# Patch embedding, attention and a quantised MLP on eight cores: the first loads in halves, one scale per block, a folded bias, split gate/up banks, and another order of steps

## The chip, the cores and the metric

One Trainium2 chip, eight cores. The batch of 32 images is divided among them, so each core computes four images with all the weights and never talks to another core. The metric is the device time of the slowest core in microseconds (us). A core has five engines that run side by side, each with its own queue: PE (TensorE, matmuls and transposes into PSUM, with PEld for its weight loads), DVE (VectorE), ACT (ScalarE), POOL (GpSimd, which cannot read PSUM) and SP, which here issues every DMA.

## What is computed

```python
h = einsum('bnp,dp->bnd', patches(x), W) + b        # 196 patches of 768 pixels -> 256
h = concatenate([h, txt], axis=1)                   # + 128 text rows: T = 324
h = h + attention(layernorm(h))                     # 16 heads of 16, causal, biases bq bk bv bo
h = h + ffn(layernorm(h))

attention: q, k, v = x @ Wq + bq, x @ Wk + bk, x @ Wv + bv
           y = softmax(mask(q k^T / 4)) @ v;  return y @ Wo + bo

ffn: fp4_linear(silu(fp4_linear(x, w_gate)) * fp4_linear(x, w_up), w_down)     # 256 -> 704 -> 256
fp4_linear(x, w) = fp4(x) @ fp4(w).T
fp4(x): blocks of 16: scale = max(max|x| / 6, 1e-12); nearest of 0 .5 1 1.5 2 3 4 6 to x / scale, times scale
```

## The kernel before

Each engine walks a list of steps written out as a table (`PE_ORDER`, `DVE_ORDER`, `ACT_ORDER`, `POOL_ORDER`, `SP_ORDER`), and a step waits on semaphores for the steps of other engines that it needs. `PE_ORDER` also names the PSUM banks (of eight) that a step writes; a step that takes over a bank waits until its previous content was read (`claim`, `freed`). Nothing is reordered when the kernel runs: a step that waits holds everything behind it in its engine's list. A step is named by a kind and numbers: image `i`, half or part, or tile `t`.

**fp32 products.** An fp32 operand is split in a rounded part (`_hi`, made by ACT or DVE) and the rest (`_lo`, a subtraction, `take_lo`), and `product` issues three matmuls, hi*hi, hi*lo and lo*hi (lines 89 to 91 of the profile).

**Start.** SP loads image 0's pixels (`patches`, tensor `region`, 588 KB), the embedding weights in two halves (`wtok`, kept in `qst`, 2 x 384 KB), image 1's pixels, `btok`, text rows, `wqk`, `wv`, `wo` with their biases, then pixels of images 2 and 3 (steps `patches in`) and the first MLP weights (`w in`). ACT rounds the pixels, POOL subtracts (`patches lo`), DVE rounds and subtracts `wtok`. PE warms up with 17 transposes, then runs `tok` (36 matmuls an image, in two steps of 18 that each take both halves of the 768 pixels). `h0` on DVE adds `btok` and takes the layernorm's statistics, `root` on POOL the inverse root, `xn` on ACT the normalised rows; `xnT` on PE turns them, ACT and DVE split them again, and `qk` and `v` are products on PE. ACT's list has image 2's pixels (`("patches", 2)`) ahead of `("xn", 0)`.

**Attention.** q and k are split in three bf16 parts (`part 1` on ACT, `rest` and `last` on POOL) and stacked by twelve DMAs an image (`stack`) into `qst`/`kst`. `max` on PE computes scores for the row maxima, DVE reduces them; POOL and PE bring the maxima (`neg`) into the stack by DMA; `exp` computes scores again, transposed and with the maximum subtracted, ACT exponentiates them, POOL masks them, `attend` multiplies them with v, and `turn`, `turnback` and `proj` bring the result through Wo. The v bias is added on DVE (line 940, twelve additions); `h0b` on POOL adds `bo` to the residual. `kst`'s constant rows are filled by two DVE memsets (line 887).

**MLP.** Weights come in eight pieces (`w scale`, `w y`, `w sq`, `w t`, `w q`, `w out`, then `wturn`). Tokens go in eleven tiles of up to 128 rows: 0 to 7 from images 0 to 2 by way of DRAM (`x2 store`, `xq in`), 8 to 10 from image 3. Quantising takes, per tile, `m scale` on DVE (line 873 maximum, 875 `m_long` = scale a little enlarged, 876 `m_scale` = plain scale, 878 reciprocal of `m_long`), `m y` on POOL (590), `m sq` on ACT (1213, 1215), `m t` on POOL (594), `m q` on DVE (1036), `m out` on POOL (601, 603, times `m_scale`). `gu` computes gate and up of a tile in three chunks of columns in three banks that it claims together; `silu` (ACT 1206) and `h` (DVE 1059) each treat the three chunks in one step; `hT` turns the quantised rows, `dn` multiplies with w_down (line 1413), and DVE adds the residual (1075).

## Time and profile before

| | |
|---|---|
| median of 3 runs | 250.33 us (250.25 to 250.35) |
| span of the profiled execution (slowest core) | 248.2 us |
| spans of the eight cores | 245.3 to 248.2 us |
| PE / PEld busy | 218.5 / 183.9 us |
| DVE busy | 205.7 us |
| POOL busy | 181.5 us |
| ACT busy | 146.6 us |

The span runs from the first to the last instruction of the slowest core; the median run is 2.1 us longer than it. Matmuls overlap, so PE's busy time is a union of overlapping records and says little on small gaps. No engine alone fills the span, so what counts is which wait ends last in each stretch, read from the stretches, the timelines of each engine and the chain of waits.

### The profile page before, as it was taken

The page shows a single profiled execution, that of the slowest core. Times are in us where ns is not written, and L with a number is a line of the kernel's source. Part 1 is how long each engine was busy: PE and PEld are TensorE (multiplying, and loading weights), DVE is VectorE, ACT ScalarE, POOL GpSimd, SP SyncE. Part 2 cuts the span into 40 slices and gives each one's busy share as a digit, 9 for nine tenths or more (in the row PEclk, how much of TensorE's full clock was granted, in tenths as well). Part 3 has the DMA queues.
Part 4 walks back from the last instruction along what each step waited for, and adds up shares of the span by engine and source line. Part 5 has one row for each costly group of instructions (what it writes and reads, how often), then busy time and mean ns, then how long its engine had stood idle before and what let it go on. Part 6 is the DMA issues. An engine that isn't in the chain of part 4 may idle for free.

```text
span 248.2 us, 5588 instructions; the slowest of 8 cores (245.3 to 248.2 us)
## 1 busy us (share of the span) xinstructions
PE 218.5 (88%) x1892; PEld 183.9 (74%) x1892; DVE 205.7 (83%) x408; ACT 146.6 (59%) x295; POOL 181.5 (73%) x245
## 2 busy tenths in 40 slices
PE   4494799989899998999999899999699997899984
PEld 4394799957766785788677568877587877699883
DVE  3781958999867999979999978787999998878882
ACT  2413667373799694777566799565555654553730
POOL 4853998874489997799868883879848789777500
PEclk9999589999999999999999999999999999999999
DMA  6996007537002670027400130300510002011002
GB/s 161 273 286 225 6 0 225 145 112 212 2 5 85 168 198 10 3 58 214 154 23 5 56 100 1 98 21 0 173 63 14 21 3 63 0 45 42 0 34 90
DMA packets 16886, 21.07 MB, mean 85 GB/s; under 512 B 2460, under 2 KB 14812, under 8 KB 16860
## 3 DMA queue, kind: packets, MB, share of 16 engines
q1 hardware_dynamic: 16860, 20.73, 28.1%
q8 instruction: 16, 0.26, 0.4%
q14 instruction: 10, 0.08, 0.1%
HBM read 9.32 MB, written 3.32 MB: 51 GB/s over the span
## 4 chain that ended last, share of the span: by engine, by line
PE 36%; DVE 17%; POOL 15%; ACT 10%; issue 8%; SPq 6%; DMA 6%; POOLq 0%; DVEq 0%; ACTq 0%
PE psum L89 5%; DMA region<-in_xT 5%; PE psum L91 5%; PE psum L90 5%; PE psum L1337 5%; PE psum L1268 5%; POOL region L590 3%; PE psum L1413 3%; POOL h L594 3%; PE psum L1251 3%; DVE region L1036 3%; PE psum L1230 3%; SPq L653 2%; ACT probs L1156 2%; DVE maxima L951 2%
## 5 line engine op out<-in xcount | busy, mean ns | idle before, releaser
L951 DVE TENSOR_REDUCE maxima<-psum 128x2 f32<-128x648 f32 (+2 forms) x56 | 45.3, 845 | 5.9 <-PE psum L1251 3.0
L1156 ACT ACTIVATE probs<-psum 128x648 f32<-128x648 f32 (+2 forms) x64 | 39.9, 657 | 10.3 <-PE psum L1268 9.7
L826 POOL TENSOR_SCALAR_AFFINE_SELECT probs<-probs 128x256 f32<-128x256 f32 (+2 forms) x64 | 31.4, 515 | 5.1 <-ACT probs L1156 4.7
L89 PE MATMUL psum<-gate_up,rounded 128*128 128x512 f32 (+3 forms) x90 | 32.4, 360 | 2.2 <-DVE rounded L84 1.7
L1096 ACT ACTIVATE rounded<-psum 128x384 fp32r<-128x384 f32 (+2 forms) x49 | 20.3, 447 | 23.3 <-PE psum L1230 23.2
L91 PE MATMUL psum<-gate_up,rounded 128*128 128x512 f32 (+3 forms) x90 | 31.4, 349 | 0.0
L90 PE MATMUL psum<-gate_up,rounded 128*128 128x512 f32 (+3 forms) x90 | 31.3, 348 | 0.0
L1251 PE MATMUL psum<-kst,qst 96*128 96x324 bf16 (+2 forms) x192 | 29.1, 249 | 0.6 <-ACT parts L1133 0.5
L1241 PE MATMUL psum<-mask_qk,identb 128*128 128x128 bf16 (+2 forms) x112 | 25.9, 245 | 1.6 <-DVE maxima L951 0.7
L89 PE MATMUL psum<-rounded 128*128 128x324 f32 (+2 forms) x80 | 25.6, 320 | 1.4 <-DVE rounded L80 1.2
L1268 PE MATMUL psum<-qst,kst 99*68 99x68 bf16 (+2 forms) x192 | 24.1, 249 | 1.5 <-DVE maxima L951 0.5
L1413 PE MATMUL psum<-rounded 128*128 128x256 f32 x187 | 24.5, 285 | 0.9 <-DVE rounded L84 0.8
L1413 PEld LDWEIGHTS psum<-rounded 128*128 128x128 f32 x187 | 23.1, 189 | 2.0 <-DVE rounded L84 1.6
L91 PE MATMUL psum<-rounded 128*128 128x324 f32 (+2 forms) x80 | 23.6, 295 | 0.0
L90 PE MATMUL psum<-rounded 128*128 128x324 f32 (+2 forms) x80 | 23.6, 295 | 0.0
L594 POOL TENSOR_TENSOR h<-region 128x704 f32<-128x704 f32 x10 | 17.5, 1747 | 5.1 <-ACT region L1215 5.1
L89 PEld LDWEIGHTS psum<-gate_up,rounded 128*128 128x128 f32 (+1 forms) x90 | 16.3, 181 | 5.0 <-issue 1.4
L590 POOL TENSOR_TENSOR region<-region,m_inv 128x704 f32<-128x704 f32 x10 | 15.4, 1545 | 5.7 <-DVE m_inv L878 4.3
L1337 PE MATMUL psum<-probs,vblk 128*32 128x324 f32 (+2 forms) x384 | 19.3, 333 | 0.4
L84 DVE SCALAR_TENSOR_TENSOR rounded<-psum,rounded 128x384 fp32r<-128x384 f32 (+4 forms) x39 | 18.0, 484 | 1.0 <-ACT rounded L1096 0.8
L1251 PEld LDWEIGHTS psum<-kst,qst 96*128 96x128 bf16 (+1 forms) x192 | 15.7, 103 | 4.0 <-ACT parts L1133 0.7
L1337 PEld LDWEIGHTS psum<-probs,vblk 128*32 128x32 f32 (+1 forms) x384 | 11.3, 110 | 9.2 <-issue 3.8
(139 smaller groups left out, 588.0 us busy)
## 6 DMA issues: line engine op xcount, KB each, us to landing
qst<-parts SPq DMA_DIRECT2D x24, 162.0 KB, 2.9
kst<-parts SPq DMA_DIRECT2D x24, 162.0 KB, 2.9
region<-in_xT SPq DMA_DIRECT2D x4, 588.0 KB, 9.5
region<-in_w_mlp SPq DMA_DIRECT2D x5, 256.0 KB, 2.7
region<-xq_dram SPq DMA_DIRECT2D x7, 128.0 KB, 2.0
region<-h_dram SPq DMA_DIRECT2D x7, 128.0 KB, 2.1
out_rows<-region SPq DMA_DIRECT2D x7, 128.0 KB, 1.7
qst<-in_w_tok SPq DMA_DIRECT2D x2, 384.0 KB, 7.0
```

The lines of the kernel that those rows point to most:

```text
L89: pe.matmul(dst, a[0], b[0], start=start, stop=False)
L90: pe.matmul(dst, a[0], b[1], start=False, stop=False)
L91: return pe.matmul(dst, a[1], b[0], start=False, stop=stop)
L594: eng.tensor_tensor(m_sum, m_addend[t % 2], m_y[t % 2], ALU.add).then_inc(done, 1)
L826: pool.affine_select(out=at, in_=at, compare_op=ALU.is_ge, fill=0.0, base=0, pattern=[[0, nh], [1, rows]], channel_multiplier=-1).then_inc ...
L951: dve.tensor_reduce(maxima[half][0:rows, c, at:at + nh].rearrange("p (a h) -> p a h", a=2), src, AX.X, ALU.max).then_inc(max_done.sem, 1)
L1156: act.activation(dst, pair(step)[0:rows, 0:banks, 0:nh // banks * w], ACT.Exp, scale=SCALE).then_inc(exp_done.sem, 1)
L1241: return pe.matmul(to[0:rows, a, 0:per * w].rearrange("p (h w) -> p h w", w=w)[:, :, q0:w], identb[0:rows, 0:rows], mask_qk[0:rows, 0:rows ...
L1251: ins = pe.matmul(to[0:rows, a, x * w:(x + 1) * w], qst[i % 2][0:ROWS, h, q0:w], kst[i % 2][0:ROWS, h, 0:w], start=x == 0 and not mask_fir ...
L1268: ins = pe.matmul(to[0:rows, a, x * w:(x + 1) * w], kst[i % 2][0:ROWS + NPART, h, slice(*KEYS[kc])], qst[i % 2][0:ROWS + NPART, h, KEYS[kc ...
L1337: ins = pe.matmul(bank(step)[VW * x:VW * (x + 1), KEYS[kc][0]:T], vblk[i % 2][0:rows, kc, h * VS:h * VS + VW], probs[0:rows, group(i, q), ...
L1413: ins = pe.matmul(to, a[:, i, :], w[:, i, :], start=i == 0 and w is wd_hi and a is hi, stop=i == FULL and a is lo)
```

## The change

- **First loads.** Pixels of image 0 and `wtok` come in halves, alternating (pixels half 0, weights half 0, pixels half 1, weights half 1). A new step `first` replaces `patches 0` and the two `wtok` steps: ACT rounds both, DVE does both subtractions, and PE runs `first` half by half over both token blocks (banks 0 and 1 at once) in place of `tok 0`. The `kst` memsets go from DVE to POOL, ahead of its list.
- **Later loads.** `wo`, `bo` and the text of images 2 and 3 become steps in `SP_ORDER`, behind `w in 0` and image 2's pixels.
- **Bias of v.** Softmax rows sum to one, so bv @ Wo is added to `bo` once: DVE makes and splits a broadcast `bv` (now 1 KB), PE runs six matmuls (`bias`), DVE adds (`bo`). `v` is then a plain copy, and moves from DVE to ACT.
- **One scale.** The second scale (line 876) goes; outputs are multiplied by `long`, and the sign flip of the turned operands takes the factor -1/LONG in place of -1.
- **Gate/up.** `gu`, `silu` and `h` are steps per chunk, with one bank each. All eight banks are open to every step.
- **Order.** All five tables are other ones.

```diff
+TURN = -1.0 / LONG
-    return dve.scalar_tensor_tensor(lo, x, -1.0, hi.bitcast(F32), ALU.mult, ALU.subtract)
+    return dve.scalar_tensor_tensor(lo, x, TURN, hi.bitcast(F32), ALU.mult, ALU.subtract)
...
-        load_patches(0)
         for k, at in enumerate(PIXEL_HALVES):
+            sp.dma_start(patches[0][:, at], xT[0][:, at]).then_inc(first_in[k], 16)
             sp.dma_start(wtok[:, at, :], w_tok[:, at, :]).then_inc(wtok_in[k], 16)
-        load_patches(1)
         sp.dma_start(btok[:], b_tok).then_inc(btok_in, 16)
         load_text(0)
-        load_text(1)
+        load_patches(1)
...
+        for k in kst:
+            under = k[ROWS:P, :, :].rearrange("p h t -> p (h t)").bitcast(F32)
+            pool.memset(under, MINUS_ONES).then_inc(kst_made, 1)
...
             dve.tensor_scalar(long, amax, LONG / 6.0, SCALE_MIN * LONG, ALU.mult, ALU.max).then_inc(long_done[which], 1)
-            dve.tensor_scalar(scale, amax, 1.0 / 6.0, SCALE_MIN, ALU.mult, ALU.max)
...
+            if kind == "first":
                 k = of[0]
                 at = PIXEL_HALVES[k]
-                dve.wait_ge(wtok_in[k], 16)
-                dve.tensor_copy(wtok_hi[:, at], wtok[:, at]).then_inc(wtok_hi_done, 1)
-                dve.wait_ge(wtok_hi_done, nth(wtok_split, k) + 1)
-                take_lo(dve, wtok_lo[:, at], wtok[:, at], wtok_hi[:, at]).then_inc(wtok_split.sem, 1)
+                dve.wait_ge(*first_hi_done.by(k, part=0))
+                take_lo(dve, patches_lo[0][:, at], patches[0][:, at], patches_hi[0][:, at]).then_inc(first_split.sem, 1)
+                dve.wait_ge(*first_hi_done.by(k, part=1))
+                take_lo(dve, wtok_lo[:, at], wtok[:, at], wtok_hi[:, at]).then_inc(first_split.sem, 1)
...
+            elif kind == "bo":
+                dve.wait_ge(bo_in, 16)
+                dve.wait_ge(*bias_ready.by())
+                dve.tensor_tensor(bo[:], bank(("bias",))[:, 0:D], bo[:], ALU.add).then_inc(bo_done.sem, 1)
...
+            elif kind == "first":
+                k = of[0]
+                at = PIXEL_HALVES[k]
+                act.wait_ge(first_in[k], 16)
+                act.activation(patches_hi[0][:, at], patches[0][:, at], ACT.Copy).then_inc(first_hi_done.sem, 1)
+                act.wait_ge(wtok_in[k], 16)
+                act.activation(wtok_hi[:, at], wtok[:, at], ACT.Copy).then_inc(first_hi_done.sem, 1)
...
+            elif kind == "v":
...
+                act.activation(to, bank(step)[0:rows, 0:D].rearrange("p (h d) -> p h d", d=HD),
+                               ACT.Copy).then_inc(v_done.sem, 1)
...
             elif kind == "silu":
-                t = of[0]
+                t, c = of
+                w = GU[c]
...
+                act.wait_ge(*gu_ready.by(t, c))
+                act.activation(m_silu[t % 2][:, GU_AT[c]:GU_AT[c] + w], bank(("gu", t, c))[:, 0:w],
+                               ACT.Silu).then_inc(silu_done.sem, 1)
```

Three places show what the tables move. At the start of ACT's list (`region` is pixels or an MLP weight piece, `rounded` and `gate_up` hold split operands), before:

```order
L1110 ACT_TABLE_LOAD
L1110 ACTIVATE gate_up<-region 128x588 x2
L1110 ACTIVATE rounded<-region 128x588 x2
L1103 ACTIVATE rounded<-qst0 128x1024
L1103 ACTIVATE rounded<-qst1 128x512 x2
L1110 ACTIVATE gate_up<-region 128x588 x2
L1118 ACTIVATE xn<-h0_0,xshift,rstd 128x256 x3
L1096 ACTIVATE rounded<-psum 128x324 x2
L1110 ACTIVATE rounded<-region 128x588 x2
L1185 ACTIVATE region<-region 128x704
L1132 ACTIVATE qkf<-psum,bqk 128x324
```

And after the change:

```order
L1126 ACTIVATE gate_up<-region 128x588
L1128 ACTIVATE gate_up<-qst0 128x768
L1137 ACTIVATE rounded<-region 128x588 x2
L1121 ACTIVATE rounded<-qst0 128x1024
L1121 ACTIVATE rounded<-qst1 128x512
L1145 ACTIVATE xn<-h0_0,xshift,rstd 128x256 x3
L1114 ACTIVATE rounded<-psum 128x324 x2
L1137 ACTIVATE gate_up<-region 128x588 x2
L1224 ACTIVATE region<-region 128x704
L1171 ACTIVATE qkf<-psum,bqk 128x324
```

The rounding of image 2's pixels now stands behind `xn 0` and `xnT 0`, and one of the two 128x512 weight roundings (`wo`) goes further back.

On POOL, the list behind its constants, before:

```order
L744 MEMSET maxima 128x24 x2
L80 TENSOR_TENSOR gate_up<-region,gate_up 128x588 x2
L768 MEMSET vblk 128x861 x2
L771 MEMSET vblk 128x3x16 x2
L80 TENSOR_TENSOR rounded<-region,rounded 128x588 x2
L750 TENSOR_TENSOR vareps<-meanvar,eps 128x3
```

And after:

```order
L761 MEMSET maxima 128x24 x2
L765 MEMSET kst 32x2592 x2
L789 MEMSET vblk 128x861 x2
L792 MEMSET vblk 128x3x16 x2
L81 TENSOR_TENSOR rounded<-region,rounded 128x588 x2
L771 TENSOR_TENSOR vareps<-meanvar,eps 128x3
```

Image 0's two subtractions left POOL, the two memsets of `kst` came.

On ACT between attention and MLP (`probs` is an exponential, `region<-psum` a silu, `attT` and `x2n` belong to attention's output and the second layernorm), before:

```order
L1156 ACTIVATE probs<-psum 68x272
L1096 ACTIVATE rounded<-psum 128x256
L1156 ACTIVATE probs<-psum 128x648
L1163 ACTIVATE attT<-psum 128x324
L1206 ACT_TABLE_LOAD
L1206 ACTIVATE region<-psum 128x256 x2
L1206 ACTIVATE region<-psum 128x192
```

And after, the rows at the same place (two further loads stand behind them, one ahead of the next `probs` and one ahead of the silus of tiles 2 and 3):

```order
L1217 ACTIVATE x_sq<-x2n 128x768
L1245 ACT_TABLE_LOAD
L1245 ACTIVATE region<-psum 128x192 x2
L1245 ACTIVATE region<-psum 128x256
L1195 ACT_TABLE_LOAD
L1195 ACTIVATE probs<-psum 128x648
L1195 ACTIVATE probs<-psum 68x272
L1245 ACT_TABLE_LOAD
L1245 ACTIVATE region<-psum 128x256 x3
L1184 ACTIVATE negturned<-psum 72x128
```

Silus of tiles 0 and 1 moved in between exponentials of image 3, and the table loads went from two in the whole list to six. On PE the second half of image 3's `max`, its `neg` and half of its `exp` steps stand behind the gate/up products of tiles 0 and 1, and on DVE the last two reductions of maxima stand among the products `h` of these tiles:

```order
L1077 TENSOR_TENSOR region<-region,psum 128x192 x2
L1077 TENSOR_TENSOR region<-region,psum 128x256
L969 TENSOR_REDUCE maxima<-psum 128x4 x2
L1077 TENSOR_TENSOR region<-region,psum 128x256 x2
L894 TENSOR_REDUCE m_amax<-region 128x44
L896 TENSOR_SCALAR m_long<-m_amax 128x44
L898 RECIPROCAL m_inv<-m_long 128x44
```

Before, the first of those products stood 28 rows behind the last reduction of maxima.

## Rows read from the trace of the kernel before

**Rows 1.** Span and granted TensorE clock of the slowest core, view of cores.

```profile
core 6: 248.2 us, clock 0.984
```

**Rows 2.** Stretches: length, busy time of each engine (xinstructions), granted clock, DMA.

```profile
0.00:29.00 29.00, 17.31 (x102) 16.55 (x103) 17.48 (x32) 10.09 (x17) 17.54 (x35) 0.94 0.68 204
29.00:50.00 21.00, 21.00 (x159) 20.64 (x157) 16.62 (x45) 12.97 (x30) 18.57 (x19) 0.92 0.38 109
50.00:140.00 90.00, 84.61 (x948) 64.63 (x948) 81.65 (x140) 62.55 (x126) 72.33 (x115) 1.00 0.30 86
140.00:154.00 14.00, 12.99 (x140) 10.01 (x139) 11.43 (x30) 13.35 (x28) 8.73 (x17) 1.00 0.21 68
154.00:170.00 16.00, 16.00 (x114) 12.83 (x113) 12.83 (x28) 10.37 (x22) 13.35 (x19) 1.00 0.15 47
170.00:215.00 45.00, 38.16 (x240) 33.10 (x239) 42.24 (x90) 23.27 (x52) 35.93 (x32) 1.00 0.15 47
```

**Rows 3.** The start, timeline of all engines: start, duration, engine, line, operation [idle before].

```profile
6.15 1.28 ACT L1110 ACTIVATE gate_up<-region 128x588 fp32r<-128x588 f32 x2 [4.08 <-DMA region<-in_xT]
...
7.87 0.90 DVE L892 CAST gate_up<-qst 128x768 fp32r<-128x768 f32 x1 [4.26 <-DMA qst<-in_w_tok]
...
8.80 2.06 DVE L80 TENSOR_TENSOR gate_up<-qst,gate_up 128x768 fp32r<-128x768 f32 x1
...
10.92 0.58 PE L89 MATMUL psum<-gate_up 128*128 128x256 f32 x1 [3.57 <-DVE gate_up L80]
...
12.00 0.96 DVE L80 TENSOR_TENSOR gate_up<-qst,gate_up 128x768 fp32r<-128x768 f32 x1
12.05 3.61 POOL L80 TENSOR_TENSOR rounded<-region,rounded 128x588 fp32r<-128x588 f32 x2
```

**Rows 4.** The chain that ended last, from 20 us on: start, duration, what.

```profile
11.20 12.30 DMA region<-in_xT
23.53 1.28 ACT gate_up L1110 x2
24.80 1.48 ACT xn L1118 x3
```

**Rows 5.** The load of wv: its issue by SP, and the group of DMA issues (KB each, us to landing).

```profile
6.73 0.70 SPq L627 DMA_DIRECT2D qst<-in_w_v  x1
...
qst<-in_w_v SPq DMA_DIRECT2D x1, 256.0 KB, 11.5
```

**Rows 6.** POOL, SP and DVE on the way to image 0's maxima, timelines by engine.

```profile
20.84 0.19 POOL L756 TENSOR_TENSOR xshift<-negmean,rstd 128x3 f32<-128x3 f32 x1
...
30.48 4.16 POOL L80 TENSOR_TENSOR rounded<-region,rounded 128x588 fp32r<-128x588 f32 x2
...
41.45 2.83 POOL L805 TENSOR_TENSOR parts<-qkf,parts 128x648 bf16<-128x648 f32 x2
...
44.36 0.82 SPq L653 DMA_DIRECT2D qst<-parts  x1
...
50.26 0.77 DVE L951 TENSOR_REDUCE maxima<-psum 128x2 f32<-128x648 f32 x1
```

**Rows 7.** DVE groups by line: count | busy us, mean ns | idle before.

```profile
L940 DVE TENSOR_TENSOR vblk<-psum,bv 128x256 f32<-128x256 f32 (+1 forms) x12 | 4.9, 413 | 3.7 <-PE psum L91 3.6
...
L876 DVE TENSOR_SCALAR m_scale<-m_amax 128x44 f32<-128x44 f32 x11 | 2.2, 201 | 0.0
```

**Rows 8.** The one table load in mid-span, ACT's timeline.

```profile
154.18 1.28 ACT L1206 ACT_TABLE_LOAD   x1
155.47 0.82 ACT L1206 ACTIVATE region<-psum 128x256 f32<-128x256 f32 x2
```

**Rows 9.** PE's timeline: tile 0's first and tile 1's first gate/up matmul, image 3 entering.

```profile
152.84 0.49 PE L89 MATMUL psum<-gate_up,rounded 128*128 128x512 f32 x1
...
156.78 0.39 PE L89 MATMUL psum<-gate_up,rounded 128*128 128x512 f32 x1
...
210.36 0.63 PE L1230 MATMUL psum<-ident,x2n 128*128 128x128 f32 x4 [1.27 <-POOL x2n L836]
```

477 lines of the change are left out of this document (251 added, 226 removed), and 94 rows, old and new, of tables (ACT_ORDER, DVE_ORDER, PE_ORDER, POOL_ORDER).

## The prediction

> **What bounds the kernel now.** I first took the view of cores, which gives the span of the slowest core [rows 1]: 248.2 us, 2.1 us under the median of 250.33, so I count changes on the span and add them to the median. Then the stretches [rows 2]. Up to 29 us PE is busy for 17.3 us only; it waits for data. From 29 to 50 us it is busy throughout. In 50 to 140 us PE (84.6 of 90) and DVE (81.7) are both nearly full. In 140 to 154 us ACT is the full engine: 13.35 of 14 us. In 170 to 215 us it is DVE, 42.2 of 45 us, while PE stands idle for 6.8 us. So the limits follow each other: loads, then PE with DVE, then ACT for a short while, then DVE.
>
> The timeline of the start [rows 3] shows why PE is late. Image 0's pixels are there at 6.15 us, half 0 of the embedding weights at 7.87; DVE rounds that half (0.90) and subtracts (2.06), and PE begins at 10.92. The chain of waits [rows 4] shows a second thing that ends later: the DMA of image 2's pixels, issued at 11.20, lands at 23.53, ACT rounds it (1.28), and only then, at 24.80, comes `xn 0`. Yet its input, POOL's `xshift`, was done at 21.03 [rows 6]. ACT's queue order costs image 0 some 3.8 us there, and the later embedding some more.
>
> **The change part by part.**
>
> *First loads.* Half of the pixels and half of the weights are 294 + 384 = 678 KB, where before 588 + 384 = 972 KB lay ahead of the first product. From 6.15 to 7.87 us, 384 KB arrived, 0.22 MB/us; 294 KB less is 1.3 us earlier, so half 0 is complete at about 6.5. ACT rounds 768 columns (2 x 588 took 1.28, so about 0.85) and DVE subtracts in 0.96 to 2.06 [rows 3]. PE begins at 8.3 to 9.4, that is 1.5 to 2.6 us earlier. The second half is complete 678 KB later, at 9.6; ACT and DVE take 1.8 more, 11.4, where before its subtraction ended at 12.96. Both are 1.5 to 2.6 us earlier and what follows up to `xshift` is as long as before, so this ends at 18.4 to 19.5 instead of 21.03, if image 1's subtraction (3.61 on POOL [rows 3]), which stands ahead of `root 0`, has started by 13; its load has hardly more bytes ahead than before. The two `kst` memsets run on POOL before that, while it has no input: nothing; if they lasted beyond 13 us, what is over would come on top.
>
> What a subtraction costs beside POOL is in two rows: 2.06 us while POOL was in its own subtraction, 0.96 for the same shape a moment later [rows 3]. The Trainium skill (SBUF — State Buffer, section "SBUF: two separate sides") says that DVE and GpSimd share a port pair under an exclusive lock, and that the loser waits for the other's whole instruction. The change puts two long POOL memsets just where DVE now subtracts; by that rule, if a memset takes the lock, the first product would start up to 2.2 us later than I say, and by the 0.96 row nothing. Of that, `xn 0` would feel what `xshift` is then later than `wv`.
>
> *`xn 0` ahead of image 2's pixels.* It now stands behind the rounding of `wqk` and `wv`. `wv` was issued at 6.73 and took 11.5 us, so it landed at 18.2 [rows 5]; the bytes ahead of it are the same. ACT needs 0.6 for it: `xn 0` starts at 18.8 to 19.5 instead of 24.80, 5.3 to 6.0 us earlier. So `wv` and `xshift` come at about the same time; that is why the first product's 1.5 to 2.6 us are not a term of their own.
>
> *Up to the first maxima.* The last stack DMA of image 0 needs POOL's `last`, which ended at 44.28; it was issued at 44.36, and the first reduction ran at 50.26 [rows 6]. POOL's work between is the same but for image 0's subtraction. With image 2's pixels landing near 22 (about 0.5 MB less is ahead of them) I count POOL on: subtraction to 26, `root 1` to 28, two `rest` to 31.3, `w out 0` to 33, the subtraction for image 3 (4.16 [rows 6]) to 37, `last`, `w y 1` and `last` to 41. That is 3.3 to 4 us earlier. PE, which had no gap between 29 and 50 us [rows 2], is up to 6.0 us ahead. So the first reduction comes 3.3 to 6.0 us earlier. I take **-5.5 us**, nearer to PE's end: before, PE was busy without a gap up to that step, so its work and not the stack came last.
>
> *DVE in the body.* Behind 50 us go six of the twelve `v` additions, 0.41 us each, and 21 of the 23 plain scales (11 tiles, 4 rows of x2, 6 pieces), 0.20 each by the tile's row [rows 7]: 2.5 + 4.2 = 6.7 us at most. DVE is full in parts only, so between 0 and -6.7 I take **-2.0**. `v` on ACT costs twelve copies of about 0.4; in 50 to 140 us ACT is busy for 62.6 of 90 us [rows 2] and that hides them. The bias product, six matmuls and one addition, about 1 us of PE and 0.4 of DVE, lies in the time when PE waits for `xn 1`: nothing, 1.0 if that cover is gone.
>
> *Chunks, banks, order.* A gate/up chunk can start when one bank is free, and MLP work of tiles 0 and 1 moves ahead of image 3's second half. DVE had 5.7 us of room in 140 to 170 us and 2.8 in the 45 us behind [rows 2]; PE's idle 6.8 us there are the most that levelling can give. I take **-1.0**, from 0 to -6.8.
>
> *Table loads.* Silus between exponentials bring four more table loads. The one in mid-span took 1.28 us, and the silu began 0.01 us behind it [rows 8]: 4 x 1.28 = 5.1 us on ACT, right in the stretch where ACT was busy for 13.35 of 14 us. Behind 154 us it had 5.6 us of room in 16 [rows 2], and the products of tiles 0 and 1 now lie there for PE to do. I take half, **+2.6**, from 0 to +5.1.
>
> The Trainium skill (ScalarE: Activation LUTs, section "What ACT_TABLE_LOAD costs") gives about 2.66 us for each switch, its drain included, and advises to group functions by table set. The row shows no such drain. By that figure the four loads would be 10.6 us, half of it 5.3, and the estimate 2.7 us higher.
>
> Sum: -5.5 - 2.0 - 1.0 + 2.6 = -5.9; 250.33 - 5.9 = **244.4 us**.
>
> **The rivals.**
>
> *Lead lost.* The start's lead is given back before the end, or is only POOL's: DVE with 81.7 of 90 us has no room to run ahead, and the start gives 3.3, the body 0 to 1, loads +2.6 to +3. 250.3 - 3.3 - 0.5 + 2.8 = 249.3; from 246.8 to 250.8. For it speaks that POOL's queue of image 0 is as long as before. Against it, PE had no gap until 50 us.
>
> *More than that.* ACT's loads fall in gaps and DVE's 6.7 us come out in full: 250.3 - 5.5 - 4.5 - 1.0 + 1.0 = 240.3, from 238.5 to 242.5. For it speaks DVE's 42.2 of 45 us.
>
> *Slower, by image 3.* The second half of image 3's maxima and exponentials stands behind gate/up of tiles 0 and 1 on PE, and ACT's loads stand ahead of its exponentials. A tile's gate/up takes 156.78 - 152.84 = 3.9 us [rows 9]. If image 3's chain, from its maxima to the last three tiles, sets the end, it comes 2 x 3.9 + 5.1 = 12.9 us later, less what the tail is spared (`dn 4` now stands ahead of tile 8, about 2) and less the 5.5 and 2.0 from above: +3.4, 253.7 us. PE did wait for image 3's rows before, but only 1.27 us [rows 9]. It decides from a wait there of about 8 us: 1.3 as now, and the 6 or so that the other terms save. A late gate/up would hold exponentials too, since silus stand ahead of them on ACT.
>
> *Not doing what it says.* If halves do not land earlier, because the DMA engines work on several transfers at a time, `xshift` stays at 21.0, `xn 0` comes at 21.1, and 2.3 us of the lead go: 246.7. That is inside the range of the forecast and the first rival.
>
> **How the numbers follow.** Forecast, 242.5 to 246.8: 0.45. Lead lost, 246.8 to 250.8: 0.23, of which 0.06 within 0.2%. More, below 242.5: 0.15. Slower by image 3, above 250.8: 0.17. A measurement tells 0.2%, 0.5 us, from no change. Faster: 0.45 + 0.15 + 0.17 = 0.77; same 0.06; slower 0.17. The range takes all but about 0.07 below and 0.13 above: 241.0 to 251.3.
>
> **What would show it.** In the profile after: PE's first product near 9 us and `xn 0` near 19; if `xn 0` waits for `xshift`, the first loads bind after all. The first reduction of maxima near 45. Four table loads between exponentials, and PE's idle time beside them: under 2 us, and they were hidden; near 5, and they are in the sum in full. The stretch from the first silu of tile 2 on: DVE's share under 94% and less idle PE time. A wait of PE of over 5 us ahead of tile 8's transposes would mean the slower rival. What would make the forecast wrong most easily is the order itself: five tables changed, and I read their effect from queues and not from times.

## The result and the profile after

The changed kernel takes **254.45 us** (median of 4 runs, 253.4 to 254.79), the kernel before 250.29 beside it: a ratio of 1.0151, 95% interval 1.0116 to 1.0187. It is 4.2 us slower by the medians (3.8 by the ratio), where I had said 244.4 us and at most 251.3. Some executions of these kernels fall in a slower state, in which the cores of a die show a lower clock: the medians of time take them in, the ratios leave them out, so what one kernel takes more or less than another is given below as the difference of their ratios times 250.3 us.

The view of cores shows that the slowest core tells only a part of it. Here are its quickest and its slowest core (span, mean granted clock):

```profile
core 1: 246.4 us, clock 0.993
...
core 6: 252.8 us, clock 0.970
```

Over all cores of the four timed runs the median span is 249.2 us and the slowest core of a run has 252.5 on average; for the kernel before it is 246.8 and 248.2. So 2.4 us were lost by the median core and 1.9 more by the one that happens to be last.

The same stretches as in [rows 2], slowest core (length, busy time of PE, weight loads, DVE, ACT, POOL, granted clock, DMA):

```profile
0.00:29.00 29.00, 21.76 (x129) 20.74 (x130) 15.67 (x35) 15.27 (x26) 20.93 (x39) 0.94 0.69 199
29.00:50.00 21.00, 20.36 (x176) 19.58 (x175) 16.04 (x37) 15.00 (x38) 20.39 (x22) 1.00 0.44 118
50.00:140.00 90.00, 77.66 (x847) 61.11 (x847) 74.25 (x127) 58.30 (x119) 66.12 (x107) 0.96 0.33 92
140.00:154.00 14.00, 13.04 (x128) 10.52 (x127) 9.70 (x23) 12.99 (x23) 8.99 (x15) 1.00 0.16 48
154.00:170.00 16.00, 14.81 (x133) 11.40 (x132) 10.40 (x25) 13.05 (x26) 11.20 (x17) 1.00 0.20 59
170.00:215.00 45.00, 42.20 (x305) 36.18 (x303) 38.88 (x83) 25.55 (x54) 33.44 (x33) 1.00 0.11 35
```

The start is better by 4.5 us of PE work before 29 us. Then, from 50 to 140 us, every engine is less busy than in [rows 2] and PE most of all: 77.66 where it was 84.61. No engine is full there; they wait for each other.

The start came as forecast (timeline of the slowest core: start, duration, engine, line, operation, idle before):

```profile
3.58 4.45 POOL L765 MEMSET kst<- 32x2592 f32 x2
...
4.10 0.69 ACT L1126 ACTIVATE gate_up<-region 128x588 fp32r<-128x588 f32 x1 [2.02 <-DMA region<-in_xT]
4.82 0.77 DVE L81 TENSOR_TENSOR gate_up<-region,gate_up 128x588 fp32r<-128x588 f32 x1 [3.63 <-ACT gate_up L1126]
...
6.58 0.84 ACT L1128 ACTIVATE gate_up<-qst 128x768 fp32r<-128x768 f32 x1 [1.79 <-DMA qst<-in_w_tok]
...
7.46 0.96 DVE L81 TENSOR_TENSOR gate_up<-qst,gate_up 128x768 fp32r<-128x768 f32 x1 [1.86 <-ACT gate_up L1128]
...
8.47 0.58 PE L90 MATMUL psum<-gate_up 128*128 128x256 f32 x1 [1.12 <-DVE gate_up L81]
...
18.32 1.10 ACT L1145 ACTIVATE xn<-h,xshift,rstd 128x256 f32<-128x256 f32 x2 [0.93 <-POOL xshift L777]
...
45.69 0.80 DVE L969 TENSOR_REDUCE maxima<-psum 128x2 f32<-128x648 f32 x1
```

PE begins at 8.47 instead of 10.92 [rows 3], `xn 0` at 18.32 instead of 24.80 [rows 4], the first reduction of maxima runs at 45.69 instead of 50.26 [rows 6]. These are the slowest core of either profile, and the one of the kernel before was late already at its start. There `xn 0` began at 22.3 to 23.3 us on the other seven cores, for instance on core 1:

```profile
23.30 1.57 ACT L1118 ACTIVATE xn<-h,xshift,rstd 128x256 f32<-128x256 f32 x3
```

By the medians over the eight cores the first reduction comes at 45.6 instead of 48.2, so the lead is 2.6 us and not 4.6. Behind it the lead goes. What PE waited for between 50 and 140 us, slowest core (line and releaser: us in total, times, longest), is new in two places and has grown in a third, the second row (0.7 us in the kernel before):

```profile
PE psum L1307 <- DMA qst<-negturned: 4.8, 4, 1.5
PE psum L1280 <- DVE maxima L969: 3.2, 6, 1.1
PE psum L1280 <- DMA qst<-parts: 2.8, 1, 2.8
```

The same view of the kernel before has for the first of them:

```profile
PE psum L1268 <- DMA qst<-negturned: 0.4, 1, 0.4
```

L1307 is an `exp` step. It needs the negated maxima, which go from POOL's `neg` through a transpose on PE (`neg`), a copy on ACT and three DMAs of SP. On all eight cores this wait is 3.4 to 4.8 us in the changed kernel, at most 0.5 before. The third row is image 2's first `max` step; its last stack DMA landed 4.66 us after its issue (chain of waits):

```profile
90.30 4.66 DMA qst<-parts
```

and on this core the clock fell right behind that wait. Stretches of core 6, and of core 1 at the same place, whose wait there was 0.6 us:

```profile
90.00:95.00 5.00, 2.27 (x36) 1.55 (x34) 2.67 (x6) 2.67 (x8) 1.88 (x4) 0.95 0.66 177
95.00:100.00 5.00, 4.92 (x28) 4.49 (x29) 3.19 (x6) 1.47 (x3) 1.06 (x1) 0.50 0.01 3
```

```profile
95.00:100.00 5.00, 5.00 (x49) 4.59 (x48) 4.40 (x7) 4.49 (x9) 4.51 (x5) 1.00 0.20 54
```

In 95 to 100 us core 6 did 28 matmuls at a granted clock of 0.50, the lower level, and core 1 did 49. Core 6 was 1.9 us behind core 1 at the first maxima and 6.8 at image 1's last exponential. It was the only one of the eight cores whose clock fell between 50 and 140 us in this execution.

### The profile page after: what moved, and what is told of

It reads as the page before. It is cut to its first block, busy times and chain, and to the rows that moved or that the text cites. A ratio compares the mean times of both kernels' runs of the same rounds, so it can differ in the third digit from the quotient of the medians.

```text
span 252.8 us, 5625 instructions; the slowest of 8 cores (246.4 to 252.8 us)
## 1 busy us (share of the span) xinstructions
PE 219.9 (87%) x1898; PEld 186.6 (74%) x1898; DVE 189.4 (75%) x374; ACT 156.5 (62%) x313; POOL 180.1 (71%) x245
## 4 chain that ended last, share of the span: by engine, by line
POOL 21%; PE 20%; DVE 20%; DMA 13%; issue 11%; ACT 8%; SPq 5%; DVEq 0%; POOLq 0%; ACTq 0%
DVE maxima L969 5%; PE psum L1469 4%; DMA bv<-in_b_v 4%; ACT probs L1195 3%; PE psum L90 3%; POOL qkf L821 3%; DMA xq_dram<-x2n 2%; PE psum L92 2%; PE psum L91 2%; DMA qst<-negturned 2%; PE psum L1307 2%; POOL h L610 2%; DMA region<-xq_dram 2%; PE psum L1269 2%; PE psum L1290 2%
## 5 line engine op out<-in xcount | busy, mean ns | idle before, releaser
L1290 PE MATMUL psum<-kst,qst 96*128 96x324 bf16 (+2 forms) x192 | 30.0, 255 | 0.4 <-ACT probs L1195 0.2
L90 PE MATMUL psum<-rounded 128*128 128x256 f32 (+2 forms) x82 | 27.7, 338 | 2.1 <-DVE rounded L81 2.0
L1307 PE MATMUL psum<-qst,kst 99*128 99x324 bf16 (+2 forms) x192 | 23.7, 251 | 5.2 <-DMA qst<-negturned 4.8
L92 PE MATMUL psum<-rounded 128*128 128x256 f32 (+2 forms) x82 | 25.3, 308 | 0.0
L91 PE MATMUL psum<-rounded 128*128 128x256 f32 (+2 forms) x82 | 25.3, 308 | 0.0
L1307 PEld LDWEIGHTS psum<-qst,kst 99*128 99x128 bf16 (+1 forms) x192 | 13.6, 103 | 10.6 <-DVE maxima L969 3.6
L1290 PEld LDWEIGHTS psum<-kst,qst 96*128 96x128 bf16 (+1 forms) x192 | 16.3, 106 | 4.7 <-DVE maxima L969 0.7
```

The source lines that it names most:

```text
L90: pe.matmul(dst, a[0], b[0], start=start, stop=False)
L91: pe.matmul(dst, a[0], b[1], start=False, stop=False)
L92: return pe.matmul(dst, a[1], b[0], start=False, stop=stop)
L1290: ins = pe.matmul(to[0:rows, a, x * w:(x + 1) * w], qst[i % 2][0:ROWS, h, q0:w], kst[i % 2][0:ROWS, h, 0:w], start=x == 0 and not mask_fir ...
L1307: ins = pe.matmul(to[0:rows, a, x * w:(x + 1) * w], kst[i % 2][0:ROWS + NPART, h, slice(*KEYS[kc])], qst[i % 2][0:ROWS + NPART, h, KEYS[kc ...
```

## Experiments

All times are medians; "before" ran beside them at 249.6 to 250.5 us, and ratios are to it, with their 95% intervals. The milestones are medians over the eight cores of one profiled execution, in us from its start: first reduction of maxima (DVE), end of image 0's exponentials (ACT), first reduction of image 2's maxima, end of image 2's exponentials, span.

| kernel | time | ratio | max 0 | exp 0 | max 2 | exp 2 | span |
|---|---|---|---|---|---|---|---|
| before | 250.3 | 1 | 48.2 | 80.6 | 92.6 | 133.2 | 246.7 |
| e1_before_order | 250.96 | 1.0012 (0.9981 to 1.0042) | 50.9 | 82.9 | 93.4 | 133.9 | 246.5 |
| e5_cut_44 | 246.34 | 0.9829 (0.9777 to 0.9881) | 46.7 | 78.3 | 88.7 | 129.1 | 242.3 |
| e15_cut_62 | 250.42 | 1.0000 (0.9976 to 1.0024) | 44.5 | 82.6 | 93.0 | 133.5 | 246.2 |
| e3_cut_97 | 253.16 | 1.0103 (1.0063 to 1.0143) | 44.5 | 80.4 | 93.3 | 135.3 | 248.0 |
| e4_cut_140 | 252.52 | 1.0082 (1.0048 to 1.0115) | 45.3 | 81.4 | 93.9 | 136.1 | 248.9 |
| after | 254.45 | 1.0151 (1.0116 to 1.0187) | 45.6 | 81.5 | 94.6 | 136.5 | 249.6 |
| e11_h0b_early | 247.77 | 0.9900 (0.9866 to 0.9934) | 47.3 | 81.1 | 91.6 | 132.1 | 245.2 |
| e17_neg_late_again | 249.87 | 1.0011 (0.9994 to 1.0029) | 46.9 | 79.8 | 92.9 | 133.5 | 246.1 |

### Which part of the order

Kernels with all of the change's new code, whose five tables follow the changed kernel up to a point and the kernel before from there on. (e2_cut_44, which an expectation names, was to be the cut at 44 us, but its tables let engines wait for each other for ever, and it gave no time; e5_cut_44 is that cut with another join.) For e5_cut_44, on POOL:

```diff
 POOL_ORDER = [
     ("vblk",), ("patches lo", 1), ("root", 0), ("w y", 0), ("patches lo", 2), ("root", 1), ("rest", 0, 0),
...
-    ("h0b", 1), ("w out", 1), ("root", 3), ("rest", 1, 0), ("rest", 1, 1), ("last", 1, 0), ("last", 1, 1), ("h0b", 2),
-    ("neg", 0, 0), ("w y", 2), ("h0b", 0), ("h0b", 3), ("neg", 0, 1), ("exp", 0, 0, 0), ("exp", 0, 0, 3),
+    ("h0b", 1), ("w out", 1), ("w y", 2), ("rest", 1, 0), ("rest", 1, 1), ("last", 1, 0), ("last", 1, 1), ("neg", 0, 0),
+    ("neg", 0, 1), ("w out", 2), ("exp", 0, 0, 2), ("exp", 0, 0, 0), ("exp", 0, 1, 3), ("root", 3), ("exp", 0, 0, 1),
```

> All of the change but its order: first loads in halves, one scale, v on ScalarE, the bias product, kst by GpSimd and gate/up chunks with banks of their own, in the order of the kernel before (xn 0 still behind image 2's pixels). Theory A, the new order of the body costs the time: this one is faster than before, about 247.5 us (2 from the start, since image 2's pixels are sent earlier, and 1 from VectorE's fewer instructions), and at least 5 us faster than after. Theory B, one of the new operations costs it (v on ScalarE, gate/up in chunks): 252 us or more.

> The changed kernel's order for the steps that began before 44 us in its profile, the order of before from there on; so against e3_cut_97 only the order between 44 and 97 us differs, and against e1_before_order only the start. Theory C, a chain through the two stack buffers sets the pace (image 0's last exponentials on TensorE, the nine us of image 2's stack DMAs, image 2's maxima), and the new order puts other steps ahead of those exponentials: image 0's exponentials end near 78 us here (81.8 in the changed kernel), image 2's maxima begin near 90, and the time is 246 to 248 us. Theory D, the start's lead is worth nothing whatever order follows, as TensorE and VectorE are full: 250 to 251 us like e1_before_order.

> The changed kernel's order up to 62 us of its profile, the order of before from there on; it splits the 6.8 us between e5_cut_44 (246.3) and e3_cut_97 (253.2). By e11_h0b_early GpSimd's two additions cost 1.5 us, and they lie before 62 us; if most of the rest is lost at the distances behind 62 us: 248 to 249 us. If the loss is made before 62 us: 251 us or more.

> The changed kernel's order up to 97 us of its profile, the order of before from there on. Theory A1, the time is lost between 45 and 97 us, where exponentials stand close behind the maxima's transposes and image 2's maxima close behind its stack: 251 us or more, near the changed kernel. Theory A2, it is lost behind 140 us, by gate/up and silus of tiles 0 and 1 ahead of image 3's second half: as fast as e2_cut_44, about 245 to 246 us.

> The changed kernel's order up to 140 us of its profile, the order of before from there on; image 3's second half is ahead of gate/up 0 again, and four table loads are gone. Theory A1, lost between 45 and 97 us: within 1 us of the changed kernel, 253 to 254 us. Theory A2, lost behind 140 us (my rival: two gate/ups of 3.9 us and 5.1 us of table loads): 246 to 248 us, 6 us or more faster than the changed kernel.

Measured: see the table. The new code in the old order is worth nothing in sum (e1: ratio 1.0012), but not nothing in each part: e1's first maxima come 2.7 us later than in the kernel before, and from there to the end it takes 195.3 us where the kernel before takes 198.7. The new start in place of the old one is then worth 4.6 us (e1 to e5), and in e5 this stays to the end: 4.2 us ahead of e1 at the first maxima, 4.2 in the span. Against the kernel before, e5's first maxima are only 1.5 us earlier. The order between 44 and 97 us costs 6.9 us (e5 to e3), the order between 97 and 140 nothing (0.5 us less, inside the intervals), the one behind 140 us 1.7 (e4 to after). e5's ratio rests on three executions, its interval is about 1.3 us to either side. Theory A1 holds, A2 falls. How the 6.9 us divide at 62 us is not sure: in e15 the clock fell at 62 to 65 us on all eight cores, so its join costs something of its own.

The 6.9 us are not lost at one place. At image 0's last exponential e3 is 2.1 us behind e5, at image 2's first maxima 4.6, at image 2's last exponential some 6. PE's waits between 45 and 97 us name what grew most. For e3, then e5, both on core 1:

```profile
PE psum L1280 <- DVE maxima L969: 3.2, 5, 1.2
PE psum L1307 <- DVE maxima L969: 1.3, 2, 1.0
PE psum L1307 <- DMA qst<-negturned: 0.9, 1, 0.9
```

```profile
PE psum L1280 <- DVE maxima L969: 0.8, 4, 0.3
```

All waits of PE for DVE's reductions of maxima in that stretch sum to 4.0 to 5.2 us on the eight cores of e3, to 2.8 to 4.7 in the changed kernel, and to 1.2 to 1.4 in e5. No run changed these alone.

### The suspected costs one by one

**Table loads.** Edit: `ACT.Silu` is `ACT.Copy` for tiles 0 and 1, so this kernel leaves out the silus of these tiles.

```diff
-                               ACT.Silu).then_inc(silu_done.sem, 1)
+                               ACT.Silu if t > 1 else ACT.Copy).then_inc(silu_done.sem, 1)
```

> The changed kernel with the silus of tiles 0 and 1 as plain copies, so that these two tiles' activation is left out and ScalarE needs one table load where it needed five; the order is the same. If the four extra loads cost their full 1.28 us each: 5 us faster than the changed kernel, 249.4 us. As I predicted (half): 251.8 us. If they lie in ScalarE's gaps: 254 us.

Measured 254.09 us, ratio 1.0153 (1.0064 to 1.0242): by the ratios no gain on the changed kernel, with about 2.4 us to either side, and from the end of image 2's exponentials to the end of the span it is 112.7 us in both (medians over the cores). The loads were there, ACT's timeline of the changed kernel has five of them:

```profile
148.85 1.28 ACT L1245 ACT_TABLE_LOAD   x1
150.14 0.83 ACT L1245 ACTIVATE region<-psum 128x192 f32<-128x192 f32 x3
150.99 1.28 ACT L1195 ACT_TABLE_LOAD   x1
...
153.31 1.28 ACT L1245 ACT_TABLE_LOAD   x1
...
162.59 1.28 ACT L1195 ACT_TABLE_LOAD   x1 [0.44 <-PE psum L1307]
...
177.11 1.28 ACT L1245 ACT_TABLE_LOAD   x1
```

Each takes 1.28 us and the next function starts 0.01 us behind it, where the next row is shown; by this run they lie in ACT's slack.

**VectorE's relief.** Edit, once in the changed kernel and once in e5_cut_44:

```diff
+            dve.tensor_scalar(spare[:, 0:amax.shape[-1]], amax, 1.0 / 6.0, SCALE_MIN, ALU.mult, ALU.max)
             dve.wait_ge(long_done[which], n + 1)
```

> The changed kernel with the plain scale computed again on VectorE (unused), 23 short instructions of about 0.2 us. If VectorE's load sets the time, as my term of -2.0 us supposed: 2 us or more slower than the changed kernel, 256.5 us. If VectorE is off the path, as its fall from 205.7 to 189.4 us busy with no gain in time suggests: the same within 0.5 us, 254.5 us.

> e5_cut_44 with the plain scale computed again on VectorE (unused), 23 instructions of 0.2 us. In the changed kernel they cost nothing (e7_scales_back), but there other waits may have hidden them. If VectorE's relief is worth something where the lead is kept: 1 to 3 us slower than e5_cut_44, 247.5 to 249 us. If not: 246.3 us, and what the body gained over the kernel before (3.2 us from the first maxima to the end) comes from v's move to ScalarE.

Measured 254.43 us (1.0170, 1.0102 to 1.0238) and 245.78 us (0.9816, 0.9779 to 0.9853): by the ratios 0.5 us more than the changed kernel and 0.3 less than e5, inside the intervals (some 1.9 and 1.6 us to either side). The median span of e12's cores is 242.5 us, e5's 242.3. No cost of the plain scales shows.

**v's place.** In e5_cut_44, v's copies from ACT to DVE:

```diff
+            elif kind == "v":
...
+                dve.tensor_copy(to, bank(step)[0:rows, 0:D].rearrange("p (h d) -> p h d", d=HD)).then_inc(v_done.sem, 1)
```

> e5_cut_44 with v's twelve copies taken from ScalarE back to VectorE (as copies; the bias stays folded). From the first maxima to the end e1_before_order and e5_cut_44 take 195.7 us (median core) where before takes 198.9, and the scales are not the reason (e12). If it is v's move to ScalarE: 2 to 3 us slower than e5_cut_44, 248.5 to 249.5 us. If v's move is worth nothing, as I priced it: within 0.7 us of 246.3 us; then it may even be faster, as e1_before_order waited 2.15 us for ScalarE's copy of v ahead of the first maxima.

Measured 251.05 us, ratio 1.0028 (1.0000 to 1.0056): 5.0 us slower than e5, more than I expected. Half of it is there at the first maxima (49.2 against 46.7 us), the other half comes behind them: to the end it takes 198.2 us, e5 195.6. PE waited between 20 and 50 us:

```profile
PE psum L90 <- DVE vblk L949: 2.9, 1, 2.9
```

In e1_before_order, where v is on ACT in the old order, the same wait is for ACT:

```profile
PE psum L90 <- ACT vblk L1156: 1.9, 1, 1.9
```

So v's copies are not free anywhere; they hold a bank of PSUM until their engine comes to them. A copy takes about 0.4 us, and one of them made PE wait 2.9. Part of the 5.0 us may be the places that I gave them on DVE.

**GpSimd's additions of the bias.** The changed kernel's POOL between image 1's parts and image 0's maxima (L815 is `h0b`, L834 to L840 a `neg`):

```profile
50.69 2.78 POOL L826 TENSOR_TENSOR parts<-qkf,parts 128x648 bf16<-128x648 f32 x2
53.43 1.81 POOL L815 TENSOR_TENSOR h<-h,bo 128x768 f32<-128x768 f32 x1
56.28 0.20 POOL L834 CAST maxparts<-maxima 128x24 bf16<-128x24 f32 x1 [1.03 <-DVE maxima L969]
...
58.36 3.60 POOL L815 TENSOR_TENSOR h<-h,bo 128x768 f32<-128x768 f32 x2
61.90 0.70 POOL L834 CAST maxparts<-maxima 128x24 bf16<-128x24 f32 x1
```

In e5_cut_44 the first `neg` follows the parts at once:

```profile
52.01 2.78 POOL L826 TENSOR_TENSOR parts<-qkf,parts 128x648 bf16<-128x648 f32 x2
54.74 0.20 POOL L834 CAST maxparts<-maxima 128x24 bf16<-128x24 f32 x1
```

I put two of them ahead in the fast kernel (e11), and three of them back in the slow one (e9):

```diff
 POOL_ORDER = [
...
-    ("last", 1, 1), ("neg", 0, 0), ("neg", 0, 1),
+    ("last", 1, 1), ("h0b", 2), ("neg", 0, 0), ("h0b", 0), ("neg", 0, 1),
```

```diff
 POOL_ORDER = [
...
-    ("last", 1, 1), ("h0b", 2), ("neg", 0, 0), ("w y", 2), ("h0b", 0), ("h0b", 3), ("neg", 0, 1),
+    ("last", 1, 1), ("neg", 0, 0), ("w y", 2), ("neg", 0, 1),
...
-    ("w y", 5),
+    ("w y", 5), ("h0b", 0),
...
-    ("x2 y", 0),
+    ("x2 y", 0), ("h0b", 3), ("h0b", 2),
```

> The mirror of e9_h0b_later: e5_cut_44, the fastest version so far, with h0b 2 and h0b 0 moved ahead of the two maxima splits of image 0 on GpSimd, as in the changed kernel (h0b 3 stays, since its input is not there yet). Theory C1: neg 0 0 comes 1.8 us later and the time is about 1.8 us longer than e5_cut_44, 248 us. Theory C2: the same as e5_cut_44, 246.3 us.

> The changed kernel with three of GpSimd's additions of the bias to whole images (h0b 2, 0 and 3, 1.8 us each) moved back behind w y 5 and x2 y 0; in the changed kernel one stands ahead of image 0's first maxima split (neg 0 0) and two ahead of the second (neg 0 1), where it delays the exponentials. Theory C1, they are what holds image 0's exponentials up: neg 0 0 comes 1.8 us earlier, image 0's exponentials and image 2's maxima too, 2 to 4 us faster than the changed kernel, 251 to 252.5 us. Theory C2, the place of the steps on TensorE alone decides it: under 0.5 us of gain, 254 us.

e11 took 247.77 us, by the ratios 1.8 more than e5, as theory C1 said. e9 took 257.19 us (1.0283, 1.0242 to 1.0325), 3.3 **more** than the changed kernel: against both theories. Image 0's exponentials did end earlier, at 80.4 instead of 81.5 us; the new place was worse. POOL at 118 us, and the stretches of that core (core 3), show it:

```profile
118.44 4.31 POOL L815 TENSOR_TENSOR h<-h,bo 128x768 f32<-128x768 f32 x2
```

```profile
120.00:124.00 4.00, 1.58 (x15) 1.23 (x12) 4.00 (x4) 3.15 (x7) 4.00 (x4) 1.00 0.68 182
124.00:128.00 4.00, 2.74 (x28) 1.64 (x29) 1.56 (x5) 0.44 (x1) 3.77 (x11) 0.59 0.00 0
128.00:132.00 4.00, 4.00 (x43) 2.48 (x42) 2.59 (x4) 0.58 (x2) 1.20 (x1) 0.56 0.03 8
```

Two additions ahead of image 2's exponentials on POOL, PE busy for 1.58 of 4 us, and then the granted clock at its lower level for most of 8 us. It did so at that place on all eight cores.

**The distance between `neg` and `exp` on PE.** Between the transpose `neg` and the first `exp` step that needs it stood, in the kernel before, 7, 15, 9, 14 and 7 steps (for `neg` 0 0, 0 1, 1 0, 1 1 and 2 0); in the changed kernel 4, 6, 5, 6 and 4. In e5_cut_44 I moved the first four `neg` later (e13, and the same kernel again as e17, for its profile); in the changed kernel I moved two earlier (e14):

```diff
 PE_ORDER = [
...
-    (("neg", 0, 0), (7,)), (("wturn", 3), (1,)), (("max", 0, 1, 8, 4), (2, 3)), (("max", 0, 2, 8, 2), (4, 5)),
+    (("wturn", 3), (1,)), (("max", 0, 1, 8, 4), (2, 3)), (("max", 0, 2, 8, 2), (4, 5)), (("neg", 0, 0), (7,)),
```

```diff
 PE_ORDER = [
...
-    (("exp", 0, 1, 3), (6, 7)), (("max", 1, 2, 6, 2), (0, 1)),
-    (("max", 1, 2, 4, 2), (2, 3)), (("max", 1, 0, 8, 8), (4, 5)), (("exp", 0, 1, 0), (6, 7)), (("neg", 0, 1), (0,)),
+    (("exp", 0, 1, 3), (6, 7)), (("neg", 0, 1), (0,)), (("max", 1, 2, 6, 2), (0, 1)),
+    (("max", 1, 2, 4, 2), (2, 3)), (("max", 1, 0, 8, 8), (4, 5)), (("exp", 0, 1, 0), (6, 7)),
```

> e5_cut_44 with four transposes of the maxima (neg 0 0, 0 1, 1 0, 1 1) moved later on TensorE and ScalarE, so that 4, 6, 5 and 6 steps stand between each and the first exponential that needs it, as in the changed kernel, where e5_cut_44 and the kernel before have 7, 15, 9 and 14. Nothing else moves. Theory E, this distance is what the new order lost (it has to cover a copy on ScalarE, three DMA issues and their landing): TensorE waits for the exponentials' DMA in three or four places and the time is 2 to 4 us longer than e5_cut_44, 248.5 to 250.5 us. Rival: the distances are long enough either way, same as e5_cut_44, 246.3 us.

> e13_neg_late again, whose time is on record (249.95 us) but whose profiled execution was disturbed by something outside (a span of 715 us), so that its waits can't be read. Theory E: about 250 us again; TensorE's wait for the exponentials' DMA in 45 to 140 us is 2 to 4 us, where e5_cut_44 has 0.4 at most, and the granted clock falls somewhere behind these waits on several cores.

> The changed kernel with neg 0 1 moved ahead by four steps on TensorE (10 instead of 6 steps ahead of exp 0 3 1) and neg 1 1 by two, ahead of turnback 0; nothing else moves. Theory E: 1 to 2 us faster than the changed kernel, 252.5 to 253.5 us, and TensorE's wait for the exponentials' DMA falls from 4.8 us (of 50 to 140 us) to under 3. Rival, GpSimd's and VectorE's late work is what the exponentials wait for in the end: 254.5 us.

e13 took 249.95 us (0.9999, 0.9976 to 1.0021), e17 249.87 (1.0011, 0.9994 to 1.0029): 4.3 and 4.6 us more than e5, from moving four small transposes on PE and their four copies on ACT. PE's waits between 50 and 140 us in e17, then in e5:

```profile
PE psum L1308 <- DMA qst<-negturned: 2.6, 3, 1.2
PE psum L1281 <- DMA qst<-parts: 1.5, 1, 1.5
```

```profile
PE psum L1307 <- DMA qst<-negturned: 0.4, 1, 0.4
```

The wait for `negturned` is 2.5 to 2.7 us on each of the eight cores, and in the fast kernel theory E holds. I expected the clock to fall there as well; it did not between 50 and 140 us, its mean is 0.990 to 1.000 on the eight cores.

Three other runs speak against reading the same price into the new order. e3 has nearly its distances (4, 6, 5, 8, 7) and all of the 6.9 us, but five of its cores wait for this DMA for 0.9 us and three for 2.0 to 2.1. e4 waits for it for 2.4 to 4.7 us and is no slower than e3. e15 has the distances 5, 15, 9, 14, 7 and no such wait on any core, and is 4.3 us slower than e5. So how much of the 6.9 us the distance explains stays open. Nor is PE's wait all that the edit does: image 2's first maxima come 4.2 us later than in e5, since `neg out 1 0` goes out later on SP's queue (medians 78.0 against 74.4 us), and image 2's stack DMAs stand right behind it.

e14 took 256.23 us (1.0206, 1.0159 to 1.0253, from three executions), 1.4 more than the changed kernel. There the early `neg` waits itself, for DVE's maxima and for POOL (0.9 and 0.5 us on core 4), and the clock falls at 66 to 68 us on six of eight cores.

**Image 0's last exponentials first.** e9, and on PE:

```diff
-    (("v", 2, 1), (7,)), (("exp", 0, 2, 3), (2, 3)), (("neg", 1, 0), (6,)), (("max", 1, 2, 10, 2), (0, 1)),
-    (("max", 1, 1, 12, 4), (2, 3)), (("exp", 0, 3, 2), (4, 5)), (("exp", 0, 3, 3), (0, 1)),
+    (("exp", 0, 2, 3), (2, 3)), (("exp", 0, 3, 2), (4, 5)), (("exp", 0, 3, 3), (0, 1)), (("v", 2, 1), (7,)),
+    (("neg", 1, 0), (6,)), (("max", 1, 2, 10, 2), (0, 1)), (("max", 1, 1, 12, 4), (2, 3)),
```

> e9_h0b_later, and image 0's last three exponentials ahead of v 2 1, neg 1 0 and two of image 1's maxima on TensorE (neg 1 0 behind them on ScalarE and GpSimd, too). By the chain through the stack buffers (last exponentials of image 0, stack of image 2, its maxima) they end about 1.5 to 2 us earlier than in e9_h0b_later and the time falls by 1 to 2 us more, 249.5 to 251 us. If TensorE's total work and not this chain sets the pace: the same as e9_h0b_later within 0.5 us.

Measured 261.94 us (1.0449, 1.0404 to 1.0493), 4.2 more than e9. Image 0's exponentials did end 1.9 us earlier (78.6 against 80.4 us), and image 2's maxima began 2.3 us *later* (96.3 against 94.1). That is no verdict on theory C. SP's list has image 2's stack DMAs right behind `neg out 1 0`, and my edit moved `neg 1 0` back. Both queues on core 0, e9 and then e10 (L673 is `neg out`, L665 the stack):

```profile
79.02 2.20 SPq L673 DMA_DIRECT2D qst<-negturned  x3
81.34 1.85 SPq L665 DMA_DIRECT2D qst<-parts  x2
```

```profile
81.27 2.20 SPq L673 DMA_DIRECT2D qst<-negturned  x3
83.58 1.64 SPq L665 DMA_DIRECT2D qst<-parts  x2
```

The stack starts as soon as SP is through with `neg out 1 0`, in e5, e17 and the changed kernel too (2.3 us behind its issue, medians over the cores). So what sets image 2's maxima is that step on SP, and e10 does not test the chain through the exponentials. PE's timeline (core 0) shows what happens instead. The exponentials, now back to back, wait for ACT, and `neg` 1 0 (L1370), with nothing left in front of it, waits for POOL:

```profile
76.94 0.64 PE L1307 MATMUL psum<-qst,kst 99*128 99x196 bf16 x8 [1.72 <-ACT probs L1195]
...
80.64 0.29 PE L1370 MATMUL psum<-identb,maxparts 128*72 128x128 bf16 x1 [2.29 <-POOL maxparts L840]
```

The clock fell behind these waits, at 75 to 80 us on all eight cores.

### The tail, and two more versions

**A warm TensorE.** The clock falls in the tail of the changed kernel too (0.57 in 241 to 245 us on core 6), after PE was busy for 1.24 us of the 4 before, ahead of `dn 8`. I added 20 matmuls:

```diff
+                for _ in range(20 if t == 8 else 0):
+                    pe.matmul(psum[:, 7 * BANK:7 * BANK + D], wd_hi[:, 0, 0:P], wd_hi[:, 0, :], start=True, stop=True)
                 pe.wait_ge(*hT_split.by_all(over(t, range(2))))
```

> The changed kernel with 20 matmuls without use (256 columns, about 2.7 us at the full clock) in TensorE's wait ahead of the down product of tile 8, the 3.3 us in front of the stretch in which every core's granted clock falls to 0.5. If the idle TensorE brings that fall and the fall is what makes the tail longer: granted clock 1.00 in 233 to 241 us and 1.0 to 2 us faster, 253 us. If the tail is set by the tiles' chain on ScalarE, VectorE and GpSimd: the clock stays up but the time is the same, 254.5 us.

Measured 255.28 us (1.0167, 1.0077 to 1.0256). The experiment missed its aim: the 20 matmuls (L1466) stand behind the wait for the bank that `dn 8` takes from `hT 8 1`, so they ran behind the gap and not in it:

```profile
238.56 4.00 PE L1466 MATMUL psum<-rounded 128*128 128x256 f32 x20 [3.18 <-DVE rounded L85]
```

What the clock in the tail costs stays open.

**The new tail on the fast kernel.** e5_cut_44 up to 134 us, the changed kernel's tables from there on.

```diff
 PE_ORDER = [
...
+    (("exp", 3, 0, 2), (4, 5)), (("wturn", 8), (6,)), (("wturn", 9), (5,)), (("xT", 0), (4,)), (("exp", 3, 1, 2), (2, 3)),
```

> e5_cut_44 up to 134 us of its profile, the changed kernel's order from there on: gate/up and silus of tiles 0 and 1 ahead of image 3's second half, the four more table loads, and its order of the tail. By my rival of image 3 it is 3 us or more slower than e5_cut_44, 250 us; by e4_cut_140 against the changed kernel (252.5 to 254.45) 1 to 2 us slower, 247.3 to 248.3 us; if only the spread of the cores made that difference, 246.3 us.

Measured 255.72 us (1.0251, 1.0225 to 1.0277). Most of it is my seam: `wturn` 8 and `xT` 0 come too early, PE waits (slowest core)

```profile
PE psum L1434 <- POOL region L876: 3.4, 1, 3.4
PE psum L1269 <- DMA region<-xq_dram: 2.7, 2, 2.2
```

and the clock falls at 136 to 138 us on every core. From the end of `turn 2` on DVE, which comes behind this fall, to the end it takes 105.5 us, e5 104.6, the changed kernel 106.4 (medians over the cores). So the new tail costs some 1 to 2 us, as e4 against the changed kernel says (1.7), and not the 10.6 us of this run.

**One piece more of the new order.** e5_cut_44 with the changed kernel's order kept to 50 us.

```diff
 PE_ORDER = [
...
-    (("max", 0, 2, 0, 2), (0, 1)), (("max", 0, 2, 12, 2), (2, 3)), (("max", 0, 1, 0, 4), (4, 5)),
+    (("max", 0, 2, 12, 2), (6, 7)), (("max", 0, 1, 0, 4), (0, 1)), (("v", 1, 1), (4,)), (("qk", 1, 3), (5,)),
```

> An attempt at a faster version: as e5_cut_44, but with the changed kernel's order kept to 50 us of its profile, short of GpSimd's early bias additions and of image 0's first transposes of maxima. In e15_cut_62 the first maxima come at 44.5 us (median core) where e5_cut_44 has 46.8. If what follows keeps that, as it kept the start's lead: 2 us faster than e5_cut_44, 244 us. If the order of image 0's maxima holds the exponentials back as much: 246.3 us.

Measured 246.69 us (0.9877, 0.9839 to 0.9916), within the intervals the same as e5. The first maxima come 2.7 us earlier (44.0), but image 0's exponentials end at 78.6 as against 78.3. Up to there it is not the first reduction that counts.

## Why the prediction was wrong

The forecast was -5.9 us, measured were +4.2.

- **The start, -5.5 us: the steps came, the term was too large.** On the slowest core the first product is at 8.47 (I had 8.3 to 9.4), `xn 0` at 18.32 (18.8 to 19.5), waiting for POOL's `xshift` as I had thought possible, and the first reduction is 4.6 us earlier than on the slowest core before (3.3 to 6.0). But that core was late at its start. Over the eight cores the medians are 23.1 to 18.7 for `xn 0` and 48.2 to 45.6 for the reduction: 2.6 us, below my range. The halved loads by themselves brought nothing in e1, where v's wait of 1.9 us may hide a part. The two memsets of `kst` did not hold up DVE: its subtractions took 0.77 and 0.96 us beside them. I had put up to 2.2 us there by the lock that the Trainium skill describes (SBUF — State Buffer, section "SBUF: two separate sides").
- **DVE in the body, -2.0: about the size, the wrong part of DVE.** From the first reduction to the end the median core takes 198.7 us before, 195.3 in e1 and 195.6 in e5, so the new code saves some 3 us there; in e18 it takes 198.2, as the earlier lead isn't used. I counted 21 scales as 4.2 of the 6.7 us at most, and no cost of theirs shows (e7, e12). With v's copies back on DVE (e16) it is 198.2 again, so most of the saving is v's. Its whole move is worth up to 5.0 us by e16, as much as all twelve copies last, though DVE is not full everywhere; that a bank hangs on each is the likely reason.
- **v on ACT, nothing: wrong at one place.** Twelve copies of 0.39 us are hidden in the body, but in the old order PE waits 1.9 to 2.2 us for one of them (e1).
- **Chunks, banks, order, -1.0, from 0 to -6.8: this is the step that failed.** Measured by the cuts it is +8.1 us: +6.9 between 44 and 97 us, -0.5 up to 140, +1.7 behind. I gave it no bound on the losing side, and priced it by what gate/up chunks could level behind 140 us; the tables had moved just as much between 50 and 140 us, and I read them there in neither the PE list nor POOL's. That the new order between 44 and 97 us costs 6.9 us is shown. What in it does so is not. Two things cost when put into the fast kernel, a later `neg` (4.3 to 4.6 us, e13 and e17) and an early `h0b` (1.8, e11), but e3, e4 and e15 don't show the waits for `neg`'s DMA in step with their times, the waits for DVE's reductions that grew most were not tested, and taking pieces out of the slow kernel did not bring time back: e9, e10 and e14 each tried it and each was slower.
- **Table loads, +2.6: too much.** Nothing by the ratio of e6 and by its spans; 2.6 us lies just outside the interval. PE's idle time between 140 and 170 us rose from 1.0 to 2.1 us, so "under 2 us, and they were hidden" held almost. The Trainium skill's figure for a switch with its drain (ScalarE: Activation LUTs, section "What ACT_TABLE_LOAD costs"), by which half of the four loads would be an estimated 5.3 us, is further off still: the rows have 1.28 us and no drain.
- **The rivals.** *Slower, by image 3* gave 253.7 us, near the measured time, but not by its mechanism: PE did not wait ahead of tile 8's transposes, and putting image 3's second half back ahead of the gate/ups (e4) gave 1.7 us, where the rival's two gate/ups and four loads came to 12.9. The number was near by chance. *Lead lost* named what happened first, the start's lead gone in the body, but not why: e5 keeps its lead in the old order. The loss then went 4 us further than the lead. *More than that* and *Not doing what it says* fell.

The chance of 0.77 for faster rested on terms of which I had a row for each saving and none for what the new order takes. Where five tables are written anew and only one end of one of them is read, the sum lacks its largest term.
